# Sum pass: one gather per 128-edge chunk into a ring of 128 slots, in place of one gather per step

## What was changed

- The sum pass gathers each of the 782 chunks (padded to 784, in 98 picks of eight) once, into a ring of 16 x 8 slots, not once per step; a step reads its chunk from the slot given by the low seven bits of the chunk's number, which TensorE loads into registers, eight per group.
- GpSimd waits for the products of ten groups behind a pick, not of two groups behind. SyncE waits for the picks that a group needs, with counts that it loads from a row in SBUF from group 12 on, and passes that on through one semaphore (`arrived`).
- ScalarE does nothing in the sum pass; the rows have 129 columns, not 131. The row of each node's last edge is made at the head of the third layer's pass instead, from a prefix sum of the in-degrees (six-bit digits in BF16, two matmuls, a scan).
- Ahead of the first layer, the source indices are also loaded by chunk (three DMAs), converted, transposed and stored as `chunk_src`, and the rows of slots and of pick counts are made. `loc_end` is now kept in the first layer only, and a small temporary of the first pass shares the memory of `S`.

TILES is 49, CHUNKS 782, GROUP 8, GROUPS 104, IT 7, SPAD 896. The diff, cut to its core:

```diff
@@ -38,6 +38,10 @@
 AVG_LOG = math.log(17.0)
 SRC_ROWS = 125
 SRC_COLS = E // SRC_ROWS
+PICKS = -(-CHUNKS // GROUP)
+PICKED = PICKS * GROUP
+RING = 16
+SETTLED = 12
 COUNTED = GROUP
 COUNTS = SRC_COLS // COUNTED
 CH = 4
@@ -154,6 +161,21 @@
     _, vals = nc.values_load_multi_w_load_instructions(
         row[0:1, bass.ds(lo, n)], engines=[engine], min_val=0, max_val=top,
         skip_runtime_bounds_check_because="the row is clamped to the last tile when it is built")
+    return vals
+def load_slots(nc, engine, g, lo):
+    _, vals = nc.values_load_multi_w_load_instructions(
+        g["slot_row"][:, bass.ds(lo, GROUP)], engines=[engine], min_val=0, max_val=RING * GROUP - 1,
+        skip_runtime_bounds_check_because="the row holds the low bits of the chunks' numbers")
+    return vals
+def load_picks(nc, engine, g, k):
+    _, vals = nc.values_load_multi_w_load_instructions(
+        g["pick_row"][:, 4 * k:4 * k + 4], engines=[engine], min_val=16 * GROUP, max_val=16 * GROUP * GROUPS)
     return vals
@@ -55,15 +59,18 @@
...
+    sb("chunk_src", [P, PICKED], I32)
+    sb("rows", [65, SPAD], I32)
+    g["tile_row"], g["slot_row"] = g["rows"][0:1, :], g["rows"][32:33, :]
+    g["pick_row"] = g["rows"][64:65, 0:4 * GROUPS]
...
@@ -363,6 +392,11 @@
...
+                sp.dma_start(by_chunk[:, 0:whole, :], src[0:whole * P * P].rearrange("(k p e) -> p k e", p=P, e=P)).then_inc(by_chunk_in, 16)
+                sp.dma_start(by_chunk[0:FULL - whole * P, whole, :],
+                             src[whole * P * P:FULL * P].rearrange("(p e) -> p e", e=P)).then_inc(by_chunk_in, 16)
+                sp.dma_start(by_chunk[FULL - whole * P:CHUNKS - whole * P, whole, 0:TAIL], src[FULL * P:E].unsqueeze(0)).then_inc(by_chunk_in, 16)
...
@@ -524,8 +558,22 @@
                 step(V.scalar_tensor_tensor(key[:], ef[:, :, P:2 * P], 1.0, v2[:], ALU.add, ALU.mult))
                 step(V.tensor_scalar(b_loc[:], locp[:], -1.0, None, ALU.add))
+                for h in range(2):
+                    V.tensor_copy(slots[32:33, h * HALF:(h + 1) * HALF], ps_c[32:33, h, 0:HALF]).then_inc(readied, 1)
+                last_chunks = ps_c[64:65, :, 0:HALF].rearrange("o h (k s) -> o h k s", s=GROUP)[:, :, :, GROUP - 1]
+                for r in range(4):
+                    for h, width in enumerate((HALF // GROUP, GROUPS - HALF // GROUP)):
+                        lo = h * (HALF // GROUP)
+                        ins = V.tensor_scalar(ready[64:65, r, lo:lo + width], last_chunks[:, h, 0:width], float(GROUP * (4 - r)), None, ALU.add)
+                ins.then_inc(readied, 1)
                 for j in range(EARLY):
                     row_shift(j)
+                dve.wait_ge(readied, 3)
+                V.tensor_single_scalar(g["slot_row"], slots[32:33, :], RING * GROUP - 1, op=ALU.bitwise_and).then_inc(readied, 1)
+                V.tensor_scalar(g["pick_row"].rearrange("o (k r) -> o r k", r=4), ready[64:65], 5, 7,
+                                ALU.logical_shift_right, ALU.logical_shift_left).then_inc(readied, 1)
+                dve.wait_ge(by_chunk_in, 16 * 3)
+                V.tensor_copy(by_chunk_f[:], by_chunk[:]).then_inc(readied, 1)
                 for j in range(EARLY, NCN + 2):
                     if j < NCN:
                         row_statistics(j)
@@ -552,7 +600,9 @@
...
+                    wide = slice(k * P, min((k + 1) * P, PICKED))
+                    V.tensor_copy(g["src_idx"][:, cols], ps_t[:, k % 2, 2 * P:3 * P])
+                    ins = V.tensor_copy(g["chunk_src"][:, wide], ps_t[:, k % 2, 3 * P:3 * P + wide.stop - wide.start])
                     then(ins)
...
@@ -601,16 +651,18 @@
...
+                pe.wait_ge(readied, 6)
                 for k in range(IT):
                     if k >= 2:
                         pe.wait_ge(v_done, 20 + k - 1)
-                    for j, m in enumerate((locp[:, k, :], key[:, k, :], ef[:, k, 0:P])):
+                    for j, m in enumerate((locp[:, k, :], key[:, k, :], ef[:, k, 0:P], by_chunk_f[:, k, :])):
...
@@ -1671,24 +1723,20 @@
 def sum_pass(nc, g, table, ACC):
     name = "s_"
-    AC = D + 3
+    AC = D + 1
     PER = 3
+    LAG = -(-(TILES - 1) // GROUP)
     with ExitStack() as ctx:
         sem = Semaphores(nc, ctx, name)
-        G = ctx.enter_context(nc.sbuf_tensor(name + "G", [P, 2, GROUP, AC], F32))
+        G = ctx.enter_context(nc.sbuf_tensor(name + "G", [P, RING * GROUP, AC], F32))
         S = ctx.enter_context(nc.sbuf_tensor(name + "S", [P, 2, GROUP, P], F32))
-        steps = ctx.enter_context(nc.sbuf_tensor(name + "steps", [P, SPAD], I32))
-        ends = ctx.enter_context(nc.sbuf_tensor(name + "ends", [P, SPAD, 2], F32))
         OUT = ctx.enter_context(nc.psum_tensor(name + "OUT", [P, 2, 3, 512], F32))
         NODES = ctx.enter_context(nc.psum_tensor(name + "NODES", [P, P], F32))
-        gathered = g["gathered"]
-        base = g["rows_gathered"][:]
+        picked = g["picked"]
+        arrived = sem("arrived")
         stood = sem("p_stood")
         start = sem("start")
-        numbered = sem("numbered")
-        ends_made = sem("ends_made")
-        ends_in = sem("ends_in")
         nodes_in = sem("nodes_in")
         s_done = sem("s_done")
         mm_done = sem("mm_done")
@@ -1697,21 +1745,25 @@
         with nc.Block() as block:
             @block.gpsimd
             def _(pool):
+                for j in range(PICKS):
+                    wait(pool, picked[j % 4], 16 * GROUP * (j // 4))
+                    wait(pool, mm_done, j - RING + LAG + 1 if j >= RING else 0)
+                    for c in range(j * GROUP, (j + 1) * GROUP):
+                        pool.indirect_dma_start(out=G[:, c % (RING * GROUP), 0:D], out_offset=None, in_=table[:, :],
+                                                in_offset=bass.IndirectOffsetOnAxis(ap=g["chunk_src"][:, c:c + 1], axis=0)).then_inc(picked[j % 4], 16)
+            @block.sync
+            def _(sp):
                 for k in range(GROUPS):
-                    wait(pool, mm_done, k - 1)
-                    for s in range(GROUP):
-                        gather_step(g, pool, table[:, :], G[:, k % 2, s, 0:D], k * GROUP + s, gathered[k % 2])
-                    if k == 0:
-                        pool.iota(steps[:], pattern=[[1, SPAD]], base=1, channel_multiplier=0).then_inc(numbered, 1)
-            @block.scalar
-            def _(act):
-                act.wait_ge(ends_made, 2)
-                def body(k, i, b):
-                    wait_alone(act, mm_done, k - 1, stood)
-                    nc.scalar.copy(G[:, b, :, D + 1:AC], ends[:, bass.ds(k * GROUP, GROUP), :]).then_inc(ends_in, 1)
-                in_groups_of_two(act, body)
+                    if k < SETTLED:
+                        for r in range(min(4, k + 1)):
+                            sp.wait_ge(picked[r], 16 * GROUP * ((k - r) // 4 + 1))
+                    else:
+                        for r, count in enumerate(load_picks(nc, mybir.EngineType.SP, g, k)):
+                            wait_alone(sp, picked[r], count, stood)
+                    sp.sem_inc(arrived, 1)
             @block.vector
             def _(dve):
@@ -1726,12 +1778,9 @@
                         V.tensor_tensor(dst, dst, OUT[:, b, s // PER, (s % PER) * AC:(s % PER + 1) * AC],
                                         ALU.add).then_inc(acc_done, 1)
-                V.memset(G[:, :, :, D:D + 1], 1.0).then_inc(start, 1)
+                V.memset(G[:, :, D:AC], 1.0).then_inc(start, 1)
                 V.memset(ACC[:], 0.0).then_inc(acc_done, 1)
                 V.tensor_copy(NODES[:], g["iota_row"][:]).then_inc(nodes_in, 1)
-                V.tensor_scalar(ends[:, :, 1], g["loc_end"][:], 0.0, g["iota_col"][:], ALU.is_ge, ALU.mult).then_inc(ends_made, 1)
-                dve.wait_ge(numbered, 1)
-                V.scalar_tensor_tensor(ends[:, :, 0], g["loc_end"][:], 0.0, steps[:], ALU.is_ge, ALU.mult).then_inc(ends_made, 1)
                 dve.wait_ge(nodes_in, 1)
                 def body(k, i, b):
@@ -1749,18 +1798,16 @@
                 def body(k, i, b):
+                    slots = load_slots(nc, mybir.EngineType.PE, g, k * GROUP)
                     wait(pe, acc_done, 1 + GROUP * (k - 1) if not isinstance(k, int) or k >= 2 else 0)
                     pe.wait_ge(s_done, k + 1)
-                    pe.wait_ge(ends_in, k + 1)
-                    pe.wait_ge(gathered[b], base[b] + 16 * GROUP * (i + 1))
-                    for s in range(GROUP):
-                        ins = nc.tensor.matmul(OUT[:, b, s // PER, (s % PER) * AC:(s % PER + 1) * AC], S[:, b, s, :], G[:, b, s, :],
-                                               start=True, stop=True)
+                    pe.wait_ge(arrived, k + 1)
+                    for s, slot in enumerate(slots):
+                        ins = nc.tensor.matmul(OUT[:, b, s // PER, (s % PER) * AC:(s % PER + 1) * AC], S[:, b, s, :],
```

(85 more changed lines are left out.)

## What the kernel has to compute

```python
deg_in = jnp.maximum(jax.ops.segment_sum(ones_e, dst, num_segments=N), 1.0)
x = feature * jax.lax.rsqrt(deg_out)[:, None]
agg = jax.ops.segment_sum(x[src], dst, num_segments=N)   # the sum pass
agg = agg * jax.lax.rsqrt(deg_in)[:, None]
h = agg @ W + b
```

## Baseline

| | before |
|---|---|
| median of 3 runs | 6568.4 us (6565.35 to 6577.77) |
| profiled execution | 6569.78 us, span 6568.0 us |
| granted TensorE clock, mean | 0.669 |
| busy in the span: PE, PEld, DVE, ACT, POOL | 3695.3, 3212.2, 3201.4, 2457.9, 3350.9 us |
| first and last start of a gather of the sum pass | 1860.9 and 3042.4 us |
| busy from 2000 to 2900 us: PE, DVE, ACT, POOL | 298.45, 273.55, 16.78, 593.96 us |

### Profiler output for the unedited kernel

One profiled execution on the slowest core, in us unless ns is written; L12 is line 12 of the kernel. 1 busy time (PEld: TensorE's weight loads), 2 busy tenths in 40 slices (PEclk: granted clock), 3 DMA queues, 4 the chain that ended last, 5 costly groups with the idle time before them and its releaser, 6 DMA issues. The chain is left out here.

```text
span 6568.0 us, 93802 instructions
## 1 busy us (share of the span) xinstructions
PE 3695.3 (56%) x21392; PEld 3212.2 (49%) x21393; DVE 3201.4 (49%) x8159; ACT 2457.9 (37%) x5549; POOL 3350.9 (51%) x3568
## 2 busy tenths in 40 slices
PE   3555555555533333335567676778566666666565
PEld 2444444444532323334566666666455555555555
DVE  3555555555643233234566666665544344344345
ACT  2444444444310000003566666663433333333333
POOL 4454545454366666665566666652344444444442
PEclk7555555555565566556788888889776666666666
DMA  4222222222111111112455545542221211112111
GB/s 96 55 57 54 58 53 58 53 58 54 32 51 45 46 47 46 47 46 61 142 149 150 148 146 150 149 145 88 40 49 45 45 46 46 45 45 46 45 46 49
DMA packets 367934, 464.86 MB, mean 71 GB/s; under 512 B 104804, under 2 KB 271191, under 8 KB 367828
## 3 DMA queue, kind: packets, MB, share of 16 engines
q0 software_dynamic: 109184, 229.49, 15.7%
q1 hardware_dynamic: 253364, 232.62, 11.5%
q10 hardware_dynamic: 5280, 1.58, 0.1%
HBM read 330.15 MB, written 134.06 MB: 71 GB/s over the span
## 5 line engine op out<-in xcount | busy, mean ns | idle before, releaser
L826 POOL DMA_INDIRECT v_G<-dr_tab,src_idx x832 | 791.7, 952 | 1016.0 <-ACT v_RH L1429 791.5
L826 POOL DMA_INDIRECT e_G<-dr_tab,src_idx x832 | 800.4, 962 | 863.5 <-DVE e_RH L1115 593.0
L826 POOL DMA_INDIRECT m_G<-dr_tab,src_idx x832 | 785.0, 943 | 509.4 <-PE m_OUT L1958 269.0
L826 POOL DMA_INDIRECT s_G<-dr_tab,src_idx x832 | 786.3, 945 | 400.4 <-issue 255.1
L1757 PE MATMUL s_OUT<-s_G,s_S 128*128 128x131 f32 x1664 | 392.2, 428 | 811.4 <-DMA s_G<-dr_tab,src_idx 777.8
L1757 PEld LDWEIGHTS s_OUT<-s_G,s_S 128*128 128x128 f32 x1664 | 364.9, 329 | 838.6 <-DMA s_G<-dr_tab,src_idx 798.0
L1726 DVE TENSOR_TENSOR ACC<-ACC,s_OUT 128x131 f32 x832 | 242.3, 291 | 777.1 <-remote 592.1
L1900 DVE TENSOR_TENSOR ACC<-ACC,m_OUT 128x256 f32 x832 | 347.6, 418 | 468.2 <-DMA raw<-in_src_dram 348.4
L1229 PE MATMUL e_OUT<-e_RH,e_S 128*128 128x144 f32 x1664 | 512.4, 477 | 1.9 <-DVE e_RH L1115 1.9
L1414 ACT COPY v_NXS<-v_NX 128x512 f32<-128x512 f32 x208 | 121.7, 585 | 1020.1 <-remote 748.0
L1957 PE MATMUL m_OUT<-m_G,m_S 128*128 128x128 f32 x1664 | 411.3, 335 | 145.4 <-issue 111.5
(11 more groups left out here) (353 smaller groups left out, 8995.7 us busy)
## 6 DMA issues: line engine op xcount, KB each, us to landing
dr_ends<-m_XB SPq DMA_DIRECT2D x416, 256.0 KB
e_LR<-dr_row_loc SPq DMA_DIRECT2D x104, 256.0 KB
m_MS<-dr_row_start SPq DMA_DIRECT2D x104, 256.0 KB
v_LR<-dr_row_loc SPq DMA_DIRECT2D x104, 256.0 KB
e_G<-dr_tab,src_idx POOLq DMA_INDIRECT x832
s_G<-dr_tab,src_idx POOLq DMA_INDIRECT x832
m_G<-dr_tab,src_idx POOLq DMA_INDIRECT x832
v_G<-dr_tab,src_idx POOLq DMA_INDIRECT x832
```

Source lines behind the costliest of these rows:

```text
L826: pool.indirect_dma_start(out=out, out_offset=None, in_=table, in_offset=bass.IndirectOffsetOnAxis(ap=g["src_idx"][:, step:step + 1], axis ...
```

## Measured

Run time stayed within half a per cent, up by 0.2%.

| | before | after the change |
|---|---|---|
| median of 42 runs | 6568.39 us (6554.11 to 6581.8) | 6582.94 us (6559.51 to 6595.73) |
| ratio to before | | 1.002, 95% interval 1.0014 to 1.0025 |
| span of the profiled execution | 6568.0 us | 6592.4 us |
| sum pass, first gather to last addition | 1860.9 to 3054.0 us: 1193 us | 1858.9 to 3060.2 us: 1201 us |

The change made the kernel 14.5 us slower, where 173 us faster had been forecast. The sum pass, which was to shrink by 190 us, is 8 us longer in the profiled executions.

The account below looks back on a forecast made before the run. The prediction took GpSimd's gathers to bound the sum pass. From 6568.4 us it subtracted 194 us for waits and 48 gathers, added 16 us for remaining products and added work, giving 6390 us; it expected 6395 us, between 6365 and 6460 us.

Parts of the forecast that it names:

- the one stream that sets the pace: Sum pass: GpSimd's gathers, back to back at 1.25 us each, were taken to set the pace, with TensorE waiting for rows.
- GpSimd's waits for products: Sum pass: GpSimd's 34 waits for products of two groups back, 134.2 us, were to vanish with the ring.
- the 48 gathers: Sum pass: 48 gathers fall out at 1.25 us each, saving 60 us.
- The doubt about the loop: Sum pass: the loop between TensorE and VectorE, with additions unexplainedly 9 us late, might not sustain 9.4 us per group.
- the case in which the loop keeps its 11.4 us a group: Sum pass: ring fills, gathers wait again, added work and register loads make it slower, near 6600 us; chance of slower 0.05.
- The tail: End of the sum pass: one or two groups of products may remain after the last rows land, about 5 us.
- The added work: Loads, conversions and transposes ahead of the first layer, 8 us; prefix sum ahead of the third layer's first products, 3 us.

## Review

### Why the prediction was wrong

The forecast was 6395 us (its sum gave 6390 us), between 6365 and 6460 us; the kernel took 6582.94 us, 1.002 of before (1.0014 to 1.0025). The main cause: while GpSimd issues gathers without a pause, the semaphore updates of the other engines come late, and a deeper ring takes away the very waits in which they caught up.

**What bounds the pass.** The prediction took GpSimd's gathers as the one stream that sets the pace, since the matmuls of a group took 3.86 us and started 9.9 us apart. Half right: the time goes with the gathers, but not by GpSimd's own stream of them. Leaving out half of the 784 gathers took 528 us off the pass. But what holds the pass back is TensorE and VectorE, which get through only three groups while GpSimd issues 24 gathers. The 9.9 us were also read from one pair of starts; over the pass a group took 11.4 us.

**The step that failed: GpSimd's waits for products, "the ring should take those waits away", 134.2 us, and with the 48 gathers 194 us.** The ring did let GpSimd run, 128 gathers at 1.25 us. In that time TensorE started 6 groups, against 13 in as long a stretch before the change; three of its starts were 31.6, 48.4 and 41.2 us apart. So the ring was full after 160 us. From there GpSimd again issued 24 gathers and stood 4.9 us, three groups in 34.6 us, the rhythm of before. When the last gather was issued 13 groups were still to start, and TensorE worked them off in 64 us. What fewer gathers had given, a last gather 51 us earlier, went there. This is the main cause of the outcome: what GpSimd had waited for was not a buffer but an update that came late, 9 us after its product in the steady rhythm, and its waits were also the pauses in which the other engines' updates got through. Two runs show it. With one more wait, so that GpSimd pauses 1.9 us after every eight gathers, the kernel took 6531.76 us, 0.9931 of before (0.9914 to 0.9948), although GpSimd now stood 97 times. And with TensorE multiplying a constant tile, so that it needed no rows, no register loads and no relay over SyncE, while the gathers went on, it took 6577.95 us, 1.0002 of before (0.9989 to 1.0014), and TensorE again started only six groups in the first 160 us; a loop that kept its free pace of 4.5 us a group beside the gathers would have let the pass end with them, by estimate 190 us earlier.

**The doubt about the loop.** The prediction saw that a group's additions began 9 us after its last product, said that nothing explained it, and gave the case in which the loop keeps its 11.4 us a group near 6600 us. Its course came true (the ring filled, the gathers waited again, 6582.94 us), though not by the loop's own work that it had in mind, and slower had been given a chance of 0.05. The lateness could have been read further in the same trace: ScalarE, VectorE and GpSimd all went on at 2123.36 to 2123.42 us, when GpSimd had stood for 4.5 us, and for their wait the profile finds no releaser. The error was to leave that common release of three engines out of the sum. The register loads, which the prediction named as what might slow the loop, did not set its pace: once the gathers were over it ran at 4.5 us a group with them, and at 4.5 us in the run without them.

**The tail, "one or two groups, about 5 us".** From the last gather's start to the last matmul's end it was 8 us before, 64 us after the change, and 8 us again with the pause.

**The added work, 8 us ahead of the first layer and 3 us at the head of the third.** In the profiled executions the first layer's first gather came 4.0 us later (109.05 to 113.04 us), but the sum pass began 2.0 us earlier than before, so nothing of this term was left by then. The third layer's pass took 1322.5 us instead of 1310.2 us: 12 us, where the prediction had 3 us. The prefix sum's instructions did lie under the gathers, as it said; the last ended at 3168.9 us, and TensorE's first transposes waited until 3169.4 us for rows. But they waited 24.2 us from the first gather's start instead of 11.4 us, because that gather took 13.89 us instead of 1.06 us, to 1 us after VectorE had zeroed the accumulator. With the prefix sum left out the gather took 1.07 us and the pass 1311.4 us, so the prefix sum brings nearly the whole term; the kernel took 1.001 of before (1.0 to 1.0019). With the zeroing cut into 49 pieces the gather took 1.07 us as well, but the kernel stood at 1.002 (1.0011 to 1.003): VectorE then stood 14.2 us for a release that the profile does not find, while GpSimd issued 32 gathers without a pause, much like the lateness of the sum pass. Why a prefix sum that comes after the gather makes it wait stays open.

**What stays open.** The profiled executions lie 24.4 us apart, not 14.5 us as the medians: the sum pass is 8.2 us longer, the third layer's 12.3 us, the start of the sum pass 2.0 us earlier, and some 6 us lie between the passes and behind them. The times, with intervals of about 0.1% each way, do not tell such terms apart; with the sum pass of before in the changed kernel the time was 1.0014 of before (1.0005 to 1.0023). Shown is that the missing gain comes from gathers issued without pause. What in them holds the updates is not known. It outlasts both the making of the descriptors and the transfers: the update at 2116.13 us came 4.2 us after the first and 3 us after the second had ended. A backlog of updates, the gathers' own among them, would fit, but was not tried. Loading of code is not it: the trace has 19 such transfers in the whole sum pass after the change, the longest of 1.2 us. Nor was it tried whether a pause after 16 gathers would do.

### What to carry to other kernels

Deeper buffering lets a producer run, and that is worth something only if its running costs the others nothing; find out what the others did in its longest uninterrupted stretch before taking the waits away. When several engines are released at one instant, long after the instruction that they waited for, the wait is not for that instruction. With indirect gathers from GpSimd here, a wait for landed rows after every eight brought the kernel to 0.9931 of before, where the same ring without it stood at 1.002 (each against the kernel before on its own chip).

### What the runs showed of the hardware that was not expected

- In runs of gathers at 1.25 us without a pause, the other engines slowed, in the kernel before after about 16 of them. In the trace's records of the sequencers (register operations and branches, which the profile's page leaves out) these took under 0.1 us as a rule and 0.70 us, 1.4 us apart, in the slow stretches: before the change 94 of 682 of them within the 16th to 23rd gather after a pause, 7 of 1961 elsewhere in the pass; with a pause every eight gathers, 6 of 3579.
- A semaphore update could come 9 us late in the steady rhythm (product done at 2107.5 us, update at 2116.13 us, with no packet moving in the last 3 us), and TensorE's waits reached 44.56 us when GpSimd did not pause for 160 us.
- One gather of GpSimd took 13.89 us and ended 1 us after a zeroing of 10.51 us on VectorE; beside the same zeroing cut in 49 it took 1.07 us. It had begun 2.4 us before the zeroing, a time in which the same gather was over in the kernel before. The Trainium skill, SBUF — State Buffer, section "SBUF: two separate sides", in its box on the "DVE blocks DMA" trap, says that GpSimd cannot write the descriptors of a DMA while VectorE runs a two-port mode. No run here shows in which mode the zeroing ran, and it does not hold every gather: in the kernel before, and in the run without the prefix sum, the gathers beside it took 0.94 us each.
